# A recommendation tower on one core: one-hot lookups in plain float32 for eleven features instead of split-precision ones for nine

### What is the reference?

```python
e = jnp.stack([tbl_f[ids[:, f]] for f in range(27)], axis=1)      # 512 x 27 x 128
dot = jnp.einsum('bnd,bmd->bnm', e, e)
r, c = np.tril_indices(27, k=-1)
h = jnp.concatenate([dot[:, c, r], dense_ctx], axis=1)             # 351 + 16
h = jnp.maximum(h @ W_top1 + b_top1, 0.0)                          # 367 x 512
h = jnp.maximum(h @ W_top2 + b_top2, 0.0)                          # 512 x 256
y = h @ W_top3                                                     # 256 x 1
```

### What was edited?

The table as loaded, in float32, is multiplied by a float32 one-hot; `high`, `low`, the rounding on ScalarE and the subtraction on VectorE go away. Features 0 and 2 (10 chunks each) become one-hot features too, so that there are eleven, and 16 features are gathered (64 gathers, four groups of transposes for each tile). ScalarE makes one chunk of eight, or two of ten. Nine groups of transposes stand between the one-hot features, and seven behind them.

```diff
-ROWS_OH = 1000
-CH = 8
-CR = ROWS_OH // CH
+CR = 125
 CA = CR // 16 * 16
-ACT_C = CH - 1
-ONEHOT = [4, 5, 6, 10, 14, 18, 22, 23, 24]
+ROWS_OH = {4: 1000, 5: 1000, 6: 1000, 0: 1250, 10: 1000, 14: 1000, 18: 1000, 2: 1250, 22: 1000, 23: 1000, 24: 1000}
+ONEHOT = list(ROWS_OH)
+CHS = [r // CR for r in ROWS_OH.values()]
+ACT_CS = [1 if ch == KINDS[0] else 2 for ch in CHS]
+DVE_CS = [ch - a for ch, a in zip(CHS, ACT_CS)]
...
-BETWEEN = [0, 1, 1, 1, 1, 1, 1, 1, 1]
+BETWEEN = [0, 1, 1, 0, 1, 1, 1, 1, 1, 1, 1]
...
-        high = sb("high", [CR, 2, CH * D], f32r)
-        low = sb("low", [CR, 2, CH * D], f32r)
-        onehot = sb("onehot", [CR, 2, CH, B], f32r)
+        onehot = sb("onehot", [CR, 2, CHM, B])
...
-                dve.wait_ge(high_ready, 2 * n + 2)
-                nc.vector.tensor_tensor(low[:, n % 2, :], table[:, n % NT, :], high[:, n % 2, :].bitcast(fp32),
-                                        ALU.subtract).then_inc(low_ready, 1)
...
-                for a in (0, half):
-                    nc.scalar.copy(high[:, n % 2, a:a + half], table[:, n % NT, a:a + half]).then_inc(high_ready, 1)
...
             def one_hot(n):
                 i = FILL_NO[("oh", n)]
                 bank_free(i)
-                for c in range(CH):
...
-                    nc.tensor.matmul(fill[:, bank(i), :], high[:, n % 2, c * D:(c + 1) * D], onehot[:, n % 2, c, :],
-                                     start=(c == 0), stop=False)
-                pe.wait_ge(low_ready, n + 1)
-                for c in range(CH):
-                    last = nc.tensor.matmul(fill[:, bank(i), :], low[:, n % 2, c * D:(c + 1) * D],
-                                            onehot[:, n % 2, c, :], start=False, stop=(c == CH - 1))
+                ch = CHS[n]
+                pe.wait_ge(table_in[n], 32)
+                for c in range(ch):
+                    if c >= DVE_CS[n]:
+                        pe.wait_ge(onehot_a, sum(ACT_CS[:n]) + c - DVE_CS[n] + 1)
                     else:
-                        pe.wait_ge(onehot_v, n * ACT_C + c + 1)
+                        pe.wait_ge(onehot_v, sum(DVE_CS[:n]) + c + 1)
+                    last = nc.tensor.matmul(fill[:, bank(i), :], table[:, n % NT, c * D:(c + 1) * D],
+                                            onehot[:, n % 2, c, :], start=(c == 0), stop=(c == ch - 1))
                 last.then_inc(filled, 1)
...
             for u in range(UNITS):
                 products(0, u)
-            transposes(1, 3)
-            transposes(1, 4)
+            for u in range(UNITS):
+                products(1, u)
             pe.wait_ge(w_in, 80)
             turn(0)
-            for u in range(UNITS):
-                products(1, u)
```

More of the change, by code:

```diff
@@ L34 @@
 assert 0 < KL and KL + ND <= P
-ROWS_OH = 1000
-CH = 8
-CR = ROWS_OH // CH
+CR = 125
 CA = CR // 16 * 16
-ACT_C = CH - 1
-ONEHOT = [4, 5, 6, 10, 14, 18, 22, 23, 24]
+ROWS_OH = {4: 1000, 5: 1000, 6: 1000, 0: 1250, 10: 1000, 14: 1000, 18: 1000, 2: 1250, 22: 1000, 23: 1000, 24: 1000}
+ONEHOT = list(ROWS_OH)
 X = len(ONEHOT)
+CHS = [r // CR for r in ROWS_OH.values()]
+CHM = max(CHS)
+KINDS = sorted(set(CHS))
+ACT_CS = [1 if ch == KINDS[0] else 2 for ch in CHS]
+DVE_CS = [ch - a for ch, a in zip(CHS, ACT_CS)]
 NT = 4
@@ L74, in tower @@
 def tower(nc, ids, ids_t, dense_t, tbls, w1, w2, cols, pick, y):
-    fp32, f32r, i32 = mybir.dt.float32, mybir.dt.float32r, mybir.dt.int32
+    fp32, i32 = mybir.dt.float32, mybir.dt.int32
     ALU = mybir.AluOpType
@@ L107, in tower @@
         ids_bc = sb("ids_bc", [P, NT, B], i32)
-        table = sb("table", [CR, NT, CH * D])
-        high = sb("high", [CR, 2, CH * D], f32r)
-        low = sb("low", [CR, 2, CH * D], f32r)
-        onehot = sb("onehot", [CR, 2, CH, B], f32r)
-        row_int = sb("row_int", [P, CH], i32)
-        row_no = sb("row_no", [P, CH])
+        table = sb("table", [CR, NT, CHM * D])
+        onehot = sb("onehot", [CR, 2, CHM, B])
+        row_int = sb("row_int", [P, len(KINDS), CHM], i32)
+        row_nos = sb("row_nos", [P, len(KINDS), CHM])
         emb = sb("emb", [P, EB, NG, D])
@@ L154, in tower @@
         onehot_a = sem("onehot_a")
-        high_ready = sem("high_ready")
-        low_ready = sem("low_ready")
         filled = sem("filled")
@@ L189, in load_onehot @@
                 sp.dma_start(ids_bc[:, n % NT, :], ids_t[f:f + 1, :].broadcast_to([P, B])).then_inc(idsbc_in[n], 16)
-                rows = tbls[f].rearrange("(p c) d -> p (c d)", c=CH)
-                sp.dma_start(table[0:CA, n % NT, :], rows[0:CA]).then_inc(table_in[n], 16)
-                sp.dma_start(table[CA:CR, n % NT, :], rows[CA:CR]).then_inc(table_in[n], 16)
+                rows = tbls[f].rearrange("(p c) d -> p (c d)", c=CHS[n])
+                size = CHS[n] * D
+                sp.dma_start(table[0:CA, n % NT, 0:size], rows[0:CA]).then_inc(table_in[n], 16)
+                sp.dma_start(table[CA:CR, n % NT, 0:size], rows[CA:CR]).then_inc(table_in[n], 16)
             sp.dma_start(ids_sb[:], ids.rearrange("(t p) f -> p t f", p=P)).then_inc(ids_in, 16)
@@ L209, in _ @@
         def _(pool):
-            nc.gpsimd.iota(row_int[:], pattern=[[1, CH]], base=0, channel_multiplier=CH).then_inc(row_made, 1)
+            for k, ch in enumerate(KINDS):
+                nc.gpsimd.iota(row_int[:, k, :], pattern=[[1, CHM]], base=0, channel_multiplier=ch).then_inc(row_made, 1)
             nc.gpsimd.memset(ident[:], 0.0).then_inc(ident_zero, 1)
@@ L226, in _, with row_no @@
                         ).then_inc(gathered[t][g], 16)
+        def row_no(n, c):
+            k = KINDS.index(CHS[n])
+            return row_nos[0:CR, k, c:c + 1]
         def take_fill(eng, copy, taken, what):
@@ L245, in make_onehot @@
                 dve.wait_ge(idsbc_in[n], 16)
-                for c in range(ACT_C):
-                    nc.vector.tensor_scalar(onehot[:, n % 2, c, :], ids_bc[0:CR, n % NT, :], row_no[0:CR, c:c + 1],
+                for c in range(DVE_CS[n]):
+                    nc.vector.tensor_scalar(onehot[:, n % 2, c, :], ids_bc[0:CR, n % NT, :], row_no(n, c),
                                             None, ALU.is_equal).then_inc(onehot_v, 1)
-                dve.wait_ge(high_ready, 2 * n + 2)
-                nc.vector.tensor_tensor(low[:, n % 2, :], table[:, n % NT, :], high[:, n % 2, :].bitcast(fp32),
-                                        ALU.subtract).then_inc(low_ready, 1)
             def take_transposes(*groups):
@@ L308, in _ @@
             nc.vector.memset(embT[:, :, :, F:SLOT].rearrange("p t b s -> p (t b) s"), 0.0).then_inc(zeros_ready, 1)
-            dve.wait_ge(row_made, 1)
-            nc.vector.tensor_copy(row_no[:], row_int[:]).then_inc(row_ready, 1)
+            dve.wait_ge(row_made, len(KINDS))
+            nc.vector.tensor_copy(row_nos[:], row_int[:]).then_inc(row_ready, 1)
             dve.wait_ge(row_ready, 1)
@@ L318, in _ @@
             turn(0)
-            take_transposes((1, 3), (1, 4))
-            take_turned(0)
             for u in range(UNITS):
                 take_products(1, u)
+            take_turned(0)
             turn(1)
             take_layer1(0)
-            take_transposes((2, 0))
+            take_transposes((2, 1))
             take_layer2(0)
+            take_transposes((2, 2))
             take_turned(1)
-            take_transposes((2, 1))
             take_layer3(0)
             take_layer1(1)
-            take_transposes((2, 2))
+            take_transposes((2, 3))
             take_layer2(1)
-            take_transposes((2, 3))
             take_layer3(1)
-            take_transposes((2, 4))
             for u in range(UNITS):
@@ L338, in _ @@
             turn(2)
-            take_transposes((3, 0), (3, 1))
+            take_transposes((3, 0))
             take_turned(2)
+            take_transposes((3, 1))
+            take_layer1(2)
             take_transposes((3, 2))
-            take_layer1(2)
-            take_transposes((3, 3))
             take_layer2(2)
             take_layer3(2)
-            take_transposes((3, 4))
+            take_transposes((3, 3))
             for u in range(UNITS):
@@ L395, in onehot_chunk @@
                 act.wait_ge(idsbc_in[n], 16)
[L396 to L406, removed]
-                for a in (0, half):
-                    nc.scalar.copy(high[:, n % 2, a:a + half], table[:, n % NT, a:a + half]).then_inc(high_ready, 1)
+                for c in range(DVE_CS[n], CHS[n]):
+                    nc.scalar.activation(onehot[:, n % 2, c, :], ids_bc[0:CR, n % NT, :], ACT.Abs, bias=row_no(n, c),
+                                         scale=-1.0).then_inc(distance_ready, 1)
+                for c in range(DVE_CS[n], CHS[n]):
+                    act.wait_ge(distance_ready, sum(ACT_CS[:n]) + c - DVE_CS[n] + 1)
+                    chunk = onehot[:, n % 2, c, :]
+                    nc.scalar.activation(chunk, chunk, ACT.Relu, bias=1.0, scale=-1.0).then_inc(onehot_a, 1)
             act.wait_ge(row_ready, 1)
             onehot_chunk(0)
```

(57 more changed lines are left out.)

### What does the profiler show before the change?

One profiled execution on the slowest core, in us unless ns is written; L12 is line 12 of the kernel. 1 busy time (PEld: TensorE's weight loads), 2 busy tenths in 40 slices (PEclk: granted clock), 3 DMA queues, 4 the chain that ended last, 5 costly groups with the idle time before them and its releaser, 6 DMA issues.

```text
span 121.3 us, 2375 instructions
## 1 busy us (share of the span) xinstructions
PE 100.3 (83%) x942; PEld 80.2 (66%) x942; DVE 66.0 (54%) x156; ACT 49.4 (41%) x92; POOL 78.2 (64%) x79
## 2 busy tenths in 40 slices
PE   4999999999949979979499989958913298698892
PEld 2344688888738858859399978828902298493780
DVE  5187929976978999106935823230780022359022
ACT  0089219964888999752322242301203013020220
POOL 2777777887777777776777777677777765000000
PEclk9999999999999999999967999995997569999999
DMA  3999999999999961021221212121121212000000
GB/s 45 199 241 254 240 235 332 299 216 232 230 221 223 240 152 49 22 65 49 61 53 50 64 43 65 43 62 51 50 58 43 65 49 61 4 5 0 0 0 1
DMA packets 6566, 13.26 MB, mean 109 GB/s; under 512 B 2422, under 2 KB 2998, under 8 KB 6556
## 3 DMA queue, kind: packets, MB, share of 16 engines
q1 hardware_dynamic: 4252, 8.40, 29.8%
q0 software_dynamic: 2304, 4.72, 15.7%
HBM read 13.11 MB, written 0.00 MB: 108 GB/s over the span
## 4 chain that ended last, share of the span: by engine, by line
POOL 61%; issue 18%; PE 9%; DVE 5%; DMA 4%; POOLq 1%; ACT 1%
POOL emb L223 61%; PE fill L541 3%; DVE prod L265 3%; PE fill L529 2%; DMA emb<-tbl_dram,ids_sb 2%; DMA ids_sb<-ids_dram 2%; POOLq L96 1%; PE sums L553 1%; PE gram L503 1%; PE fill L485 1%; DVE pairs L275 1%; DVE h L300 1%; PE fill L519 0%; ACT pairsT L373 0%; DVE y_sb L305 0%
## 5 line engine op out<-in xcount | busy, mean ns | idle before, releaser
L223 POOL DMA_INDIRECT emb<-tbl_dram,ids_sb x72 | 77.4, 1075 | 23.2 <-issue 21.6
L247 DVE TENSOR_SCALAR onehot<-ids_bc,row_no 125x512 fp32r<-125x512 int32 x63 | 25.8, 481 | 6.1 <-DMA ids_bc<-ids_t_dram 3.8
L265 DVE COPY_PREDICATED prod<-pick_sb,gram 128x112 f32<-128x112 int32 x48 | 13.5, 284 | 16.7 <-ACT prod L368 15.5
L485 PE MATMUL fill<-ident,emb 128*128 128x128 f32 x72 | 12.0, 286 | 11.9 <-DMA emb<-tbl_dram,ids_sb 11.9
L503 PE MATMUL gram<-embT 128*64 128x54 f32 x512 | 18.7, 244 | 1.8 <-issue 1.1
L503 PEld LDWEIGHTS gram<-embT 128*64 128x64 f32 x512 | 18.3, 159 | 2.6 <-issue 2.6
L471 PE MATMUL fill<-onehot,high 125*128 125x512 f32 x72 | 19.2, 407 | 0.0
L485 PEld LDWEIGHTS fill<-ident,emb 128*128 128x128 f32 x72 | 8.4, 145 | 15.1 <-issue 14.2
L475 PE MATMUL fill<-onehot,low 125*128 125x512 f32 x72 | 17.9, 390 | 0.0
L559 PE MATMUL fill<-ident 128*128 128x512 f32 x26 | 14.3, 712 | 1.6 <-POOL ident L213 1.6
L475 PEld LDWEIGHTS fill<-onehot,low 125*128 125x128 f32 x72 | 13.5, 188 | 2.8
(11 more groups left out here) (26 smaller groups left out, 43.7 us busy)
## 6 DMA issues: line engine op xcount, KB each, us to landing
table<-tbl_dram SPq DMA_DIRECT2D x9, 448.0 KB
ids_bc<-ids_t_dram SPq DMA_DIRECT2D x9, 256.0 KB, 9.5
emb<-tbl_dram,ids_sb POOLq DMA_INDIRECT x72, 3.1
w_sb<-w_dram SPq DMA_DIRECT2D x1, 768.0 KB, 15.2
w_sb<-w_dram SPq DMA_DIRECT2D x1, 512.0 KB, 16.0
table<-tbl_dram SPq DMA_DIRECT2D x9, 52.0 KB
ids_sb<-ids_dram SPq DMA_DIRECT2D x1, 54.0 KB, 2.1
pairsT<-dense_t_dram SPq DMA_DIRECT2D x1, 32.0 KB, 16.3
```

The lines of the kernel that those rows point to most:

```text
L223: nc.gpsimd.indirect_dma_start(out=emb[:, t % EB, n, :], out_offset=None, in_=tbls[f], in_offset=bass.IndirectOffsetOnAxis(ap=ids_sb[:, t, ...
L247: nc.vector.tensor_scalar(onehot[:, n % 2, c, :], ids_bc[0:CR, n % NT, :], row_no[0:CR, c:c + 1], None, ALU.is_equal).then_inc(onehot_v, 1)
L265: nc.vector.copy_predicated(prod[:, t % 2, u * UNIT:(u + 1) * UNIT, :], pick_sb[:, k, :].unsqueeze(1).broadcast_to([P, UNIT, MERGED]), gra ...
L485: last = nc.tensor.transpose(fill[:, bank(i), (n - a) * P:(n - a + 1) * P], emb[:, t % EB, n, :], ident[:])
```

### How long did it take before?

| what | value |
|---|---|
| time, median of 3 runs (lowest to highest) | 126.27 us (125.68 to 127.03) |
| time of the profiled execution | 123.14 us |
| its span | 121.3 us |
| TensorE busy | 100.3 us, 83% |
| GpSimd busy | 78.2 us, 64% (the gathers, line 223: 72, 1075 ns each) |
| VectorE busy | 66.0 us, 54% |
| ScalarE busy | 49.4 us, 41% |
| one-hot products, line 471 and line 475 | 72 + 72, 19.2 + 17.9 us busy |
| transposes, line 485 | 72, 12.0 us busy; 11.9 us of idle before them, for the gathers' DMA |
| warm-up and filler, line 559 (float32, 128x512) | 13 calls, 26 records, 14.3 us busy |
| first one-hot product starts at | 13.41 us |
| first pairwise product (line 503) starts at | 54.01 us |
| chain that ended last | GpSimd's gathers 61%, gaps between instructions 18%, TensorE 9%, VectorE 5% |

### Faster or slower?

The edit cost 21.3% of the run time.

The changed kernel takes 153.03 us (median of 10 runs, 152.59 to 155.47). The kernel before takes 126.31 us over the same comparison (10 runs, 124.91 to 129.3). The ratio is 1.213, with a 95% interval of 1.209 to 1.218. The profiled execution took 153.69 us, with a span of 151.5 us. The gap between the spans (30.2 us) is larger than that between the medians (26.7 us), mostly because the profiled execution of before, at 123.14 us, was quicker than any of these ten.

The account below looks back on a forecast made before the run. The prediction took TensorE's one-hot stage to bound the kernel: 83 us from 13.4 on, ending at 97, then 52 us of work behind it, a span of 149, or 153 us by the timed runs; range 147 to 158.

Parts of the forecast that it names:

- What a float32 product costs: TensorE's one-hot products: 0.43 us a record, 0.85 us a product, where a chunk's two float32r products cost 0.47.
- When the stage ends: TensorE's one-hot stage: 92 products (78 us) and nine groups of transposes, 83 us from 13.4, ending at 97.
- the work taken away is worth nothing: ScalarE's rounding and VectorE's subtraction: they lay beside TensorE's one-hot work; no saving was counted for them.
- eight gathers fewer are worth nothing here: GpSimd's chain: some 10 us shorter, but every needed gather has landed when the one-hot stage ends at 97 us.
- The work behind the stage: TensorE's work after the one-hot stage: 67.4 us before, 52 us left after three subtractions.
- the gathers' waits: TensorE's waits for gathers behind the one-hot stage: 9.6 us that would go away.
- five groups of transposes: TensorE's transposes behind the one-hot stage: five groups fewer there, 2.2 us less.
- the excess of the low clock: Products behind the one-hot stage, 5.49 us a tile against 3.94 at full clock: up to 4 us would go.
- The last step: Whole kernel: from a span of 149 us, 28 more than before, to 153 us by the timed runs.
- The way to the other side: One-hot products at 0.47 us a chunk: TensorE needs 43 us, GpSimd sets the end, about 118 us; faster given 3%.

### Why was the prediction right?

**The main cause.** A one-hot product (a chunk of 125 rows by 128 columns with 512 samples) in plain float32 takes TensorE 0.86 us, and the two float32r products that it replaces take 0.45 to 0.47 us together. The changed kernel has 92 of them in a row, so its pairwise products start at 97.9 us instead of 54.0. With only the pair of float32r products put back in the changed kernel they start at 63.0, and the span falls from 151.5 to 116.4 us, while everything behind that point takes the same time (53.4 against 53.6 us). With only the float32 products put into the kernel before, that one goes from 124.39 to 136.83 us; the two further features, 20 more products, make up most of the rest.

**What a float32 product costs: right, though not read off.** The prediction looked at the warm-up matmuls of the kernel before, which have the same width and type. It read 0.36 us a record from their count in a stretch and up to 0.46 from another place, and took 0.43, which is 0.85 us a product; neither reading gives that value. The 0.36 is a misreading: the count of a stretch includes records that only reach into it. In the changed kernel the stretch from 60 to 62 us, in the one-hot stage, counts the same six records, and there they start 0.429 us apart. With 0.36 the 92 products would have come to 66 us instead of 79. In the changed kernel sixteen records of eight products span 7.03 us, the last of them 0.59; the fifteen steps are 0.429 us each, 0.86 a product. The same reading for float32r, eight records in 1.98 us with a last one of 0.39, gives 0.227 a product: a float32 product costs 3.8 times a float32r one. The Trainium skill, FP8 and Floating Point Precision, section TensorE Precision Notes, says that a true float32 matmul makes four passes through the array, against the reduced-precision kind that reads float32 and truncates it. The section does not name float32r; if it is that kind, the ratio of 3.8 agrees.

**When the stage ends: right, at 97 us.** 92 x 0.86 = 79.0 us, nine groups of transposes at 0.44 = 4.0 and a start at 14.0 give 97.0, and the last of its work ends at 97.1. The prediction's own terms (78.2, nine groups at 0.45, a start at 13.4) add up to 95.7, which it rounded up to 83 us of stage and to 97. It took the pairwise products to follow at once; they start 0.8 us later, at 97.86, after a wait for ScalarE's copy of the last feature.

**That the work taken away is worth nothing: right.** The rounding on ScalarE and the subtraction on VectorE lay beside TensorE's products. In the changed kernel VectorE waits 46.1 us and ScalarE 58.2 us for those products, so a shorter list of theirs could not bring the end nearer.

**That eight gathers fewer are worth nothing here: right.** The prediction said that every gather has landed when the one-hot stage ends. The last gather starts at 87.9 us in the changed kernel, and the transposes that need it run at 134.5. In the kernel before with float32 products and all 72 gathers, no transpose waits for a gather either. What the gathers held back was the kernel before, with 9.6 us of waits from 59 us on. The prediction has these gathers end at 98.7 us; the last one starts later, which changes nothing in its sum:

```profile
101.25 0.94 POOL L223 DMA_INDIRECT emb<-tbl_dram,ids_sb  x1 [0.30 <-issue]
```

**The work behind the stage: right in kind, 1.6 us low.** The prediction took 67.4 us and subtracted the gathers' waits (9.6), five groups of transposes (2.2) and the excess of the low clock (up to 4), which leaves 52; measured are 53.6. The waits did go. Of the 13.7 us that came back, 10.5 came with the float32 products alone, in the old order and with the old gathers. The five groups were a little less: 42 transposes became 28, at 0.11 us each 1.5 us. Missed were waits for VectorE: 1.92 us before the turn of tile 2, and 1.11 us for the copy of the turned pairs of tile 0, which stands behind the products of tile 1 in VectorE's list. Only the second comes with the new order alone: the old order with float32 products has a wait of 1.50 us before the same turn, and in the kernel before a wait of 3.27 us for a gather stood in its place. The clock was 1.00 in both stretches below, of the changed kernel, where it was 0.85 from 54 to 100 us before:

```profile
97.86:120.60 22.74, 20.54 (x362) 19.08 (x362) 12.50 (x39) 5.78 (x18) 0.00 (x0) 1.00 0.01 2
120.68:151.50 30.82, 24.07 (x371) 20.54 (x370) 14.16 (x41) 6.17 (x18) 0.00 (x0) 1.00 0.01 2
```

These are two stretches of the changed kernel, from the stretch view: length, busy time of TensorE, its weight loads, VectorE, ScalarE and GpSimd, then the granted clock, the DMA share and GB/s.

**The last step hid two errors, and that the figure came out to the tenth is luck.** The span was forecast as 149 us and was 151.5: 0.9 us too little for the start of the pairwise products and 1.6 for the work behind it. From span to time the prediction added 4 us. It gives no working for that: 28 us on the 126.27 of the kernel before would be 154, and the step there, 5 us, comes from a profiled execution that was quicker than its median. In the changed kernel the median lies 1.5 us over the profiled span. So 2.5 us too little and 2.5 us too much cancelled, and the figure of 153 is closer to the measured 153.03 than its terms deserve. The mechanism and the price of a product, which make up most of the sum, were right by themselves.

**The way to the other side.** The prediction said that products at 0.47 us a chunk would leave about 118 us, with GpSimd's gathers at the end. With float32r pairs in the changed kernel the profiled execution took 118.23 us and the median was 123.32. The size was fair for the execution at full clock, the mechanism was not: that kernel's last gather starts at 94.4 us and its last transposes at 99.4 wait for nothing. TensorE's one-hot stage, in which it is busy 36.4 of the 37 us from 13 to 50, followed by 53 us of work in a fixed order, sets the end. A table's load of 11.9 us stands in that kernel's chain too, so that the loads are close behind.

### What carries over to other kernels?

Before a matmul is moved to plain float32 to save the preparation of a split, look in the profile for a matmul of the same width in that type (here the warm-up) and multiply. Here two float32r products cost about half of one float32 product, and the rounding and subtraction are only a cost if the engine that does them is waited for. When one resource's work goes down and another's goes up, follow both to the end: eight gathers fewer were worth nothing once TensorE was later than they were. And split the span at the point where the stages meet: the 44 us lost ahead of it are the products, and of the 14 regained behind it 10.5 are waits and low clock that went because that point came later.

### What did the runs show that had not been expected?

- With one float32r product for each chunk the stage hardly got shorter (4.4 us), and TensorE had to wait 5.2 us for a table. In the stretch from 29.4 to 33.0 us its granted clock was 0.50, the lower level of 1.2 GHz, after 5.2 us without a matmul; there eight products took 3.75 us instead of 2.1. The row is from the stretch view of that kernel, in the columns above:

```profile
29.42:33.00 3.58, 3.58 (x9) 2.70 (x10) 2.56 (x8) 3.55 (x6) 2.97 (x3) 0.50 1.05 269
```

- The share of the weight loads fell from 66% to 55% of the span while TensorE became the only limit, because a float32 record keeps the array for 0.43 us behind a load of 0.19. The Trainium skill, Perfetto Trace Analysis, section Identifying the Most-Contended Engine, names the busy share of the weight loads, beside the share of the peak arithmetic, as a measure of how near TensorE is to its roofline, and of its headroom. As a sign of the limit it misleads here: in the one-hot stage of the changed kernel (14.0 to 96.9 us) the weight loads were busy 38.4 of 82.9 us, 46%, while the matmuls left no idle time. The busy share of the matmuls, which the section warns of, rose from 83% to 92% with the time. Whether the kernel came nearer to its roofline is another question, and no run here shows it.
